# Layer 0 of a graph network: x read from PSUM, matrices of two tiles side by side, and another order on VectorE

## What was changed

In layer 0, x stays in PSUM (two banks of two tiles each, hence four tiles at a time) and VectorE's products read it there; ScalarE's copies of x are gone. Weights are made for four tiles at a time, two tiles side by side in the two halves of the array's rows (lower: tiles 0 to 3, upper: tiles 4 to 7), and x in the same way, in steps 0 and 2 of a group; x is made for the next group and weights for the one after it. Weights of four tiles leave PSUM in one copy. The hidden layer of the MLP shares a bank with the weights, and is made in step 1 for the group after the one whose weights are made. VectorE's `finish` of an older group moves from behind the products to between their halves; two of a half's products become one, and one is split in two. The tiles of a group are taken in another order in layer 0 (`tile_at`), for which the unit vectors are stored in that order in the setup. The loads are issued in another order.

```diff
 ...
-X_ROUNDS = ((4, 5), (6, 7), (0, 1), (2, 3))
+X_COLS = 256
 ...
+def tile_at(layer, place):
+
+    if layer:
+        return place
+    return 4 * (place // 2 % 2) + 2 * (place // 4) + place % 2
+
+
+def plus(i, b, n):
+
+    return i + (b + n) // 2, (b + n) % 2
+
+
+def inside(i, b):
+
+    return not isinstance(i, int) or 0 <= 2 * i + b < GROUPS
 ...
-        self.nc.vector.tensor_tensor(v, v, bc(self.inv[:, :], 2, 3), ALU.mult).then_inc(self.unit, 1)
+        v = v.rearrange("p (g t) i -> p g t i", t=G)
+        inv = self.inv[:, :].rearrange("p (g t) -> p g t", t=G)
+        by_place = self.by_place[c % 2][:, :].rearrange("p (g t i) -> p g t i", t=G, i=3)
+        if c > 1:
+            dve.wait_ge(self.stored[c % 2], 16)
+        for q in range(4):
+            t = tile_at(0, 2 * q)
+            ins = self.nc.vector.tensor_tensor(by_place[:, :, 2 * q:2 * q + 2, :], v[:, :, t:t + 2, :],
+                                               bc(inv[:, :, t:t + 2], 3, 3), ALU.mult)
+        ins.then_inc(self.unit, 1)
 ...
-        w_ps, turned_ps, mapped_ps, sums_ps, x_ps = k.banks[1:3], k.banks[3:5], k.banks[5], k.banks[6], k.banks[7]
+        w_ps, turned_ps, mapped_ps, sums_ps, x_ps = k.banks[0:2], k.banks[2:4], k.banks[4], k.banks[5], k.banks[6:8]
+        both_w_ps = k.psum[0:P, 0:2 * BANK].rearrange("p (u c) -> p u c", u=2)
+        all_x_ps = k.psum[0:P, 6 * BANK:8 * BANK].rearrange("p (t c) -> p t c", c=X_COLS)
 ...
-                def load_early(i, b):
-
-                    g = i * 2 + b
-                    if not x_window:
-                        if due(i):
-                            sp.wait_ge(gathered[b], i * (16 * G))
-                        sp.dma_start(idx_in[b][0:P, :], idx[:, bass.ds(g * G, G)]).then_inc(indexed[b], 16)
+                def load_indices(i, b):
+
+                    if due(i):
+                        sp.wait_ge(gathered[b], i * (16 * G))
+                    sp.dma_start(idx_in[b][0:P, :], idx[:, bass.ds((i * 2 + b) * G, G)]).then_inc(indexed[b], 16)
+
+                def load_features(i, b):
+
                     if due(i):
                         sp.wait_ge(hid_psum[b], i)
-                    sp.dma_start(ef_in[b][:, :], ef[bass.ds(g * 128, 128), :]).then_inc(features[b], 16)
+                    sp.dma_start(ef_in[b][:, :], ef[bass.ds((i * 2 + b) * 128, 128), :]).then_inc(features[b], 16)
 
 ...
-                        sp.wait_ge(x_psum, (i * 2 + (b - 1)) * len(X_ROUNDS))
+                        for half in (0, 1):
+                            sp.wait_ge(x_psum[half], half_of(i, b, 0) - 2)
 ...
                 def fc1_of(i, b):
+
+                    last = before(i, b)
                     pe.wait_ge(features[b], (i + 1) * 16)
-                    if due(i) or b:
-                        pe.wait_ge(hid_ready[1 - b], i + b)
-                    nc.tensor.matmul(hid_ps[:, 0:4 * P], fc1[:, :], ef_in[b][:, :], start=True,
+                    if exists(last[0]):
+                        pe.wait_ge(w_ready, half_of(*last, 0) + 1)
+                    nc.tensor.matmul(w_ps[0][:, 0:4 * P], fc1[:, :], ef_in[b][:, :], start=True,
                                      stop=True).then_inc(hid_psum[b], 1)
 
-                def weights_of(i, b, q, j, t):
-                    half, cols = 64 * (t // 4), (t % 4) * P
-                    return nc.tensor.matmul(w_ps[q % 2][0:P, j * WCOLS:(j + 1) * WCOLS],
-                                            hid[b][half:half + 64, cols:cols + P], fc2[half:half + 64, 0:WCOLS],
-                                            start=True, stop=True)
-
-                def x_of(b, m, t):
-                    half, cols = NEAR * (t // 4), (t % 4) * P
-                    return nc.tensor.matmul(x_ps[0:P, m * CH:(m + 1) * CH],
-                                            hot[b][half:half + NEAR, cols:cols + P],
-                                            xw[b][half:half + NEAR, :], start=True, stop=True)
-
-                def weights(i, b, q):
-
-                    if q % 2:
-                        return
-                    if q == 0:
-                        pe.wait_ge(hid_ready[b], i + 1)
-                    if due(i) or b or q:
-                        pe.wait_ge(w_ready[0], nth(i, b, q))
-                        pe.wait_ge(w_ready[1], nth(i, b, q))
+                def weights(i, b, r):
+
+                    ahead = (i, b) if r == 0 or not inside(*after(i, b)) else after(i, b)
+                    pe.wait_ge(hid_ready[ahead[1]], ahead[0] + 1)
+                    if due(i) or b or r:
+                        pe.wait_ge(w_ready, half_of(i, b, r))
                     for j in (0, 1):
-                        lower = weights_of(i, b, 0, j, q + j)
-                        upper = weights_of(i, b, 1, j, G // 2 + q + j)
-                    lower.then_inc(w_psum[0], 1)
-                    upper.then_inc(w_psum[1], 1)
-
-                def weights_and_x(i, b, q):
-
-                    if q == 0:
-                        pe.wait_ge(hid_ready[b], i + 1)
+                        for half in (0, 1):
+                            cols, rows = (2 * r + j) * P, slice(64 * half, 64 * half + 64)
+                            ins = nc.tensor.matmul(w_ps[half][0:P, j * WCOLS:(j + 1) * WCOLS],
+                                                   hid[b][rows, cols:cols + P], fc2[rows, 0:WCOLS],
+                                                   start=True, stop=True)
+                            if j:
+                                ins.then_inc(w_psum[half], 1)
+
+                def nodes_of(i, b, h):
+
+                    if h == 0:
                         pe.wait_ge(window_in[b], (i + 1) * 32)
                         pe.wait_ge(hot_ready, i * 2 + (b + 1))
-                    if due(i) or b or q > 1:
-                        pe.wait_ge(w_ready[q % 2], nth(i, b, q))
-                    if due(i) or b or q:
-                        pe.wait_ge(x_ready, rounds(i, b, q))
-                    for j, t in enumerate(X_ROUNDS[q]):
-                        w = weights_of(i, b, q, j, 2 * q + j)
-                        x = x_of(b, j, t)
-                    w.then_inc(w_psum[q % 2], 1)
-                    x.then_inc(x_psum, 1)
+                    if due(i) or b or h:
+                        pe.wait_ge(x_used, half_of(i, b, h))
+                    for j in (0, 1):
+                        for half in (0, 1):
+                            cols, rows = (2 * h + j) * P, slice(NEAR * half, NEAR * half + NEAR)
+                            ins = nc.tensor.matmul(x_ps[half][0:P, j * X_COLS:j * X_COLS + CH],
+                                                   hot[b][rows, cols:cols + P], xw[b][rows, :],
+                                                   start=True, stop=True)
+                            if j:
+                                ins.then_inc(x_psum[half], 1)
 
 ...
-                        ins = nc.tensor.matmul(sums_ps[0:P, j * SUMS:(j + 1) * SUMS], same[b][:, 2 * q + j, :],
+                        ins = nc.tensor.matmul(sums_ps[0:P, j * SUMS:(j + 1) * SUMS],
+                                               same[b][:, tile_at(layer, 2 * q) + j, :],
 ...
+                def ahead(i, b, q):
+
+                    if q % 2 == 0:
+                        weights(i, b, q // 2)
+                    elif q == 1 and inside(*after(i, b)):
+                        fc1_of(*after(i, b))
+
+                def slot(i, b):
 
                     one = before(i, b)
                     two = before(*one)
@@ -1318,45 +1354,28 @@
                         last = (i, b, q - 1) if q else (*one, 3)
                         if exists(last[0]):
                             map_pair(*last)
-                        if q == 0:
-                            next_hidden()
                         turn(i, b, q)
-                        next_weights(q)
+                        if x_window and q % 2 == 0 and inside(*after(i, b)):
+                            nodes_of(*after(i, b), q // 2)
+                        if inside(i + 1, b):
+                            ahead(i + 1, b, q)
                         done = (*two, q + 2) if q < 2 else (*one, q - 2)
                         if exists(done[0]):
                             sum_pair(*done)
 ...
-                        nc.scalar.activation(hid[b][:, :], hid_ps[:, 0:4 * P], ACT.Relu).then_inc(hid_ready[b], 1)
+                        nc.scalar.activation(hid[b][:, :], w_ps[0][:, 0:4 * P], ACT.Relu).then_inc(hid_ready[b], 1)
 ...
-                def weights(i, b, q):
-                    if q == 0:
-                        if due(i):
+                def weights(i, b, r):
+                    if due(i):
+                        act.wait_ge(messages[b], i * 2 + (r - 1))
+                        if layer:
                             act.wait_ge(messages[b], i * 2)
-                    act.wait_ge(w_psum[q % 2], nth(i, b, q) + 1)
-                    first = 2 * q if x_window else G // 2 * (q % 2) + 2 * (q // 2)
```

(167 more changed lines are left out.)

62 lines of the change are left out of this document (20 added, 42 removed).

## The program it belongs to

```python
h = jnp.maximum(_layernorm(x, axis=-1), 0.0)
s = h[:, :64] @ W_nl0;  v = jnp.einsum('nmi,mk->nki', h[:, 64:].reshape(N, 32, 3), W_nl1)
sh1 = SQRT3 * edge_attr / jnp.linalg.norm(edge_attr, axis=-1, keepdims=True)
w = jax.nn.relu(edge_feature @ W_fc1) @ W_fc2
w0, w1, w2, w3, w4 = jnp.split(w, [64, 128, 160, 192], axis=-1)
xs = s[dst];  xv = v[dst]
out0a = w0 * xs
out0b = w3 * (jnp.einsum('emi,ei->em', xv, sh1) * INV_SQRT3)
out1a = (w1 * xs)[:, :, None] * sh1[:, None, :]
out1b = w2[:, :, None] * xv
out1c = w4[:, :, None] * (jnp.cross(xv, sh1[:, None, :]) * INV_SQRT2)
tp = jnp.concatenate([out0a, out0b, out1a.reshape(E, -1), out1b.reshape(E, -1), out1c.reshape(E, -1)], axis=-1)
agg = jax.ops.segment_sum(tp, src, num_segments=N) / DENOM
```

## The kernel as it stood

| | |
|---|---|
| time, median of three (lowest to highest) | 5731.71 us (5726.72 to 5733.42) |
| profiled execution: its time, its span | 5731.62 us, 5729.8 us |
| busy: PE (matmul), PEld (weight load) | 4988.7 us (87%), 4161.2 us (73%) |
| busy: VectorE, ScalarE, GpSimd | 4230.9 us (74%), 2938.5 us (51%), 4314.5 us (75%) |
| stretch 2000 to 3000 us: PE, VectorE, ScalarE, GpSimd | 977.52, 795.19, 733.79, 849.02 us |

### Profiler output for the unedited kernel

How to read it: one execution, slowest core, us unless ns; L and a number is a source line. 1 busy time by engine, 2 the same in 40 slices (tenths; PEclk the granted TensorE clock), 3 DMA queues, 4 the chain that set the end, 5 groups by cost and what they waited for, 6 DMA issues and landing times. The chain is left out here.

```text
span 5729.8 us, 165972 instructions
## 1 busy us (share of the span) xinstructions
PE 4988.7 (87%) x54556; PEld 4161.2 (73%) x54556; DVE 4230.9 (74%) x9948; ACT 2938.5 (51%) x8755; POOL 4314.5 (75%) x3297
## 2 busy tenths in 40 slices
PE   4899999999999999999999983688888888888884
PEld 2688888888888888888888872566666666666663
DVE  6677787777778877777787766577766666776766
ACT  3577777777777777777777754222222222222221
POOL 3388888888888888888888881677777777777773
PEclk8899999999999999999999996899999999999997
DMA  7477777766676766767777665444444444444444
GB/s 246 97 140 119 119 119 119 119 116 117 117 119 119 119 119 117 117 116 119 119 119 119 119 91 186 106 102 101 101 101 101 101 101 101 101 101 101 101 100 141
DMA packets 661358, 671.37 MB, mean 117 GB/s; under 512 B 211354, under 2 KB 595570, under 8 KB 661300
## 3 DMA queue, kind: packets, MB, share of 16 engines
q0 software_dynamic: 312160, 305.25, 35.8%
q1 hardware_dynamic: 349140, 365.45, 22.5%
HBM read 449.05 MB, written 221.31 MB: 117 GB/s over the span
## 5 line engine op out<-in xcount | busy, mean ns | idle before, releaser
L1177 POOL DMA_INDIRECT acc<-e_outs,e_slot x1600 | 2737.8, 1711 | 604.6 <-issue 267.2
L1212 POOL DMA_INDIRECT e_xg<-table,e_idx x1600 | 1529.5, 956 | 665.4 <-issue 513.6
L1234 PE MATMUL psum<-fc,e_hid 64*125 64x224 f32 x3200 | 819.8, 376 | 78.1 <-ACT e_hid L1459 63.9
L1309 PE MATMUL psum<-e_mapped,e_same 125*125 125x194 f32 x3200 | 739.3, 352 | 13.4 <-ACT e_outs L1512 7.1
L1499 ACT ACTIVATE e_mapped<-psum 125x448 f32<-125x448 f32 x800 | 435.4, 544 | 543.6 <-PE psum L1297 543.6
L1575 ACT ACTIVATE e_mapped<-psum 128x480 f32<-128x480 f32 x200 | 114.2, 571 | 1130.2 <-PE psum L1400 1082.7
L1234 PEld LDWEIGHTS psum<-fc,e_hid 64*125 64x125 f32 x3200 | 529.3, 184 | 226.2 <-issue 219.4
L1755 DVE TENSOR_TENSOR e_msg<-e_xg,psum 125x1024 f32<-125x1024 f32 x200 | 244.3, 1221 | 586.1 <-DMA e_xg<-table,e_idx 304.8
L1309 PEld LDWEIGHTS psum<-e_mapped,e_same 125*125 125x125 f32 x3200 | 498.9, 186 | 242.6 <-issue 192.9
L1240 PE MATMUL psum<-e_xw,e_hot 64*125 64x160 f32 x3200 | 649.1, 323 | 0.0
L1283 PE MATMUL psum<-ident,e_msg 125*128 125x125 f32 (+1 forms) x4800 | 646.2, 270 | 0.0
(11 more groups left out here) (191 smaller groups left out, 10160.6 us busy)
## 6 DMA issues: line engine op xcount, KB each, us to landing
e_ef<-in_ef SPq DMA_DIRECT2D x400, 250.0 KB
e_keyrow<-in_src_row SPq DMA_DIRECT2D x200, 500.0 KB
e_row_of<-in_dst_row SPq DMA_DIRECT2D x400, 125.0 KB
nodes_acc<-acc SPq DMA_DIRECT2D x54, 480.0 KB, 5.8
acc<-e_outs,e_slot POOLq DMA_INDIRECT x1600, 3.7
e_xg<-table,e_idx POOLq DMA_INDIRECT x1600
acc<-e_mapped SPq DMA_DIRECT2D x200, 96.0 KB
e_xw<-table SPq DMA_DIRECT2D x400, 40.0 KB
```

The lines of the kernel that those rows point to most:

```text
L1177: pool.indirect_dma_start(k.acc[layer][j % ACCS], bass.IndirectOffsetOnAxis(ap=slot[b][:, j:j + 1], axis=0), outs[b][:, j, :], None, compu ...
L1212: pool.indirect_dma_start(xg[b][:, j, :], None, k.table[layer], bass.IndirectOffsetOnAxis(ap=idx_in[b][:, j:j + 1], axis=0)).then_inc(gath ...
L1234: return nc.tensor.matmul(w_ps[q % 2][0:P, j * WCOLS:(j + 1) * WCOLS], hid[b][half:half + 64, cols:cols + P], fc2[half:half + 64, 0:WCOLS] ...
L1309: ins = nc.tensor.matmul(sums_ps[0:P, j * SUMS:(j + 1) * SUMS], same[b][:, 2 * q + j, :], row, start=True, stop=True)
```

## Measured

Change in run time: -0.32%.

| | before | after |
|---|---|---|
| median of ten runs (lowest to highest) | 5727.99 us (5725.86 to 5735.26) | 5707.09 us (5694.97 to 5742.15) |
| ratio, 95% interval | 1 | 0.9968 (0.9953 to 0.9984) |
| span of the profiled execution | 5729.8 us | 5703.5 us |
| layer 0: first scatter starts, last one ends | 228.7, 3456.2 us | 219.8, 3431.0 us |
| the 1,600 scatters: time over 1.542 us each, summed | 270.6 us | 214.8 us |

The kernel is 0.32% faster. The last three lines are read from the scatters' records in the two traces. They hold the result: from the first scatter to the last, the chain went from 3227.5 to 3211.3 us. In both kernels, 1,600 scatters of 1.542 us with gaps of 0.303 us make 2951.7 us of it. The time in which VectorE holds scatters up fell by 56 us, and the time in which GpSimd has nothing to do rose by 40 us. The chain also starts 8.9 us earlier.

A forecast was written before the change was run, and what follows sets the result against it. TensorE and GpSimd were taken as nearly saturated in layer 0, with GpSimd setting the time after the change: 0.45 us less a group, 15.7 us, times 200 groups is 90 us, giving 5,640 us, range 5,555 to 5,725 us.

The forecast's parts named there:

- TensorE's pace: Layer 0's edge loop: TensorE's work falls from 16.1 to 15.0 us a group of eight tiles.
- the case that scatters are hardly disturbed: Layer 0: if VectorE hardly disturbs GpSimd's scatters, TensorE's 15.0 us a group gives about 5,520 us.
- GpSimd then sets the time: Layer 0: GpSimd's eight scatters bound the loop, 14.8 us a group undisturbed, 15.7 us as predicted.
- Products that read x from PSUM do not hold scatters: Layer 0: VectorE's first five products of each half, reading x from PSUM, stop disturbing scatters; otherwise nothing gained, 5,730 us.
- The sum's one term: Layer 0: a third of the 1.35 us VectorE costs GpSimd goes, 0.45 us a group, 90 us in 200 groups.
- The slower way: Layer 0: TensorE waits for VectorE's release of x in both halves, 0.4 us a group, 5,812 us; slower given 0.09.

## Review

### Why the prediction was right about the engines and too high on the gain

The main cause of the small gain: after the change GpSimd's scatters set the pace of layer 0. The holds, the time that scatters lose to VectorE, fell by 86 us beside the products with x but rose by 30 us beside other instructions, so that only 56 us went; and 40 us of new gaps, in which GpSimd waits, came in. The rest of the loop became 237 us faster (with half of the scatters left out, 5482.96 us after the change against 5719.97 us before it, one run each), and almost none of that shows.

- **TensorE's pace, said to fall from 16.1 to about 15.0 us a group: right.** With half of the scatters left out, a group took 14.87 us after the change and 16.13 us before. (For the case that scatters are hardly disturbed, 1.1 us less in 200 groups gives 5,512 us, where the prediction wrote about 5,520 us.)
- **GpSimd then sets the time, with 14.8 us a group undisturbed: right.** 1.542 us and a gap of 0.303 us, eight times, are 14.76 us, and the scatters leave GpSimd only 42 us to wait in the whole layer.
- **Products that read x from PSUM do not hold scatters: right.** Of the 419 scatters that started beside one, all together lost 0.3 us; before, 389 that started beside two such products with x in SBUF lost 86.1 us. With x copied to SBUF again, the holds rose from 215 to 354 us and the time to 5847.12 us. The Trainium skill (SBUF — State Buffer, Who interferes with whom) states that VectorE contends with a GpSimd instruction that reads SBUF when it has two SBUF inputs, and with one at most only in a two-port performance mode. For the products the traces agree, with these numbers. The one-hot for x, with one SBUF tensor, held 193 scatters too, for 28.1 us before; that it ran in such a mode is not shown by any run here.
- **The sum's one term, that a third of the 1.35 us a group which VectorE costs GpSimd goes (0.45 us), as the products with x are a third of VectorE's work: this step failed.** The holds fell from 1.35 to 1.07 us a group, 0.28 us. Those beside the products did go, 86.1 to 0.3 us or 0.43 us a group; but the step took all others as fixed, and they rose from 184.5 to 214.5 us. That the share of the products came out near a third was luck, as holds do not go by VectorE's busy time. The comparison of keys took 9% of it both before and after (149 of 1,590 us, 1000 to 3000 us), but met 2 of the 1,600 scatters before, for 1.5 us, and 148 after, for 72.9 us. A scatter is held at one point, about 0.12 us after its start, for what is left of the instruction then in flight, so that a long instruction costs more than its share, and it matters where the scatters fall. Before, the eight scatters of a group fell in nearly the same places in each of 200 groups (198 scatters met the subtraction of the cross products, 195 the finish, 193 the one-hot), and the group's period varied by 0.10 us; after, by 0.69 us (standard deviations, 1000 to 3000 us). That TensorE's even steps had kept the places is likely, but no run tests it. With the three longest instructions cut in four they cost 27 us in place of 140 us; but the scatters then met other instructions, and only 39 us of holds went in all.
- **What the sum left out: GpSimd runs dry.** Gaps went from 2.0 to 41.7 us. The change makes x one group ahead in place of two, so VectorE's products wait for TensorE's current group, which can wait for ScalarE, which waits for a scatter to land; and the slots (the scatters' target rows, from VectorE), without which GpSimd can't start the next group, stood behind those products. TensorE's granted clock, which the prediction did not count either, adds to this: in one chain it was 0.54 for 7.20 us behind such a wait, and 9.82 us passed where 6.30 us is the median. How much of the gaps the clock makes is not shown. With the slots moved between the halves of the products, the gaps fell to 16.3 us and the time to 5680.82 us, 0.9897 of before against 0.9968 for the change.
- **The slower way, TensorE waiting for VectorE's release of x: it did not come.** TensorE's time before its matmuls of x was 40.5 us in 2000 us, none of it put down to VectorE.

The sum as measured: 56 us of holds less, 40 us of gaps more, and 9 us of an earlier first scatter, which the prediction had not counted, make 25 us; the layer's last scatter ended 25.2 us earlier, and the median fell by 21 us. The forecast was 90 us less, 5,640 us. The range, to 5,725 us, still holds 5707.09 us, but the gain is less than a quarter of the forecast.

### What to carry to other kernels

When two engines are bound alike, taking a step from one buys what the other has to spare; leave out part of the other's work in one run of each kernel, and its share of the gain is told at once. GpSimd's indirect scatters lost time here to single VectorE instructions that read only SBUF (most with two inputs), so count the long ones and see what is in flight when a scatter starts; a mean share of busy time does not give the loss. And whatever feeds the pacing engine (here the slots) belongs ahead of work that can wait.

### What the runs showed of the hardware

An indirect scatter of 125 rows of 192 numbers takes GpSimd 1.542 us and a gap of 0.303 us. VectorE held it from one moment on, about 0.12 us after its start: 314 scatters with no VectorE instruction in flight at that moment lost under 0.5 us in all (changed kernel).

The other way round, it depends on the instruction. Subtractions with two SBUF inputs that ran wholly inside a scatter took 552 ns, the others 551 ns (kernel before). But of 194 one-hots made while the changed kernel's scatters ran, 23 took 0.67 to 0.70 us in place of 0.48 us; each of them ran inside a scatter and ended 0.27 us before the scatter did. One of them, at 1220.20 us:

```profile
1219.46 1.70 POOL L1215 DMA_INDIRECT acc<-e_outs,e_slot  x1 [0.30 <-issue]
...
1220.20 0.70 DVE L1610 TENSOR_SCALAR e_hot<-e_row_of,near_rows 128x500 f32<-128x500 int32 x1
```

The Trainium skill (SBUF — State Buffer, SBUF: two separate sides) states that whichever starts first, GpSimd's instruction or one of VectorE's with two SBUF inputs or in a two-port mode, gets the shared ports for its whole instruction. For two-input instructions inside a scatter these traces differ, and the measurement decides.

A hold can also run on through several VectorE instructions that follow without a gap: with the three longest instructions cut into pieces, one lasted 1.43 us, through six of them. When it does is not settled.
